# Another order of calls on four engines, and of the PSUM work banks, in a fused convolution and attention kernel

### What is the reference?

```python
# block 0
perceived = depthwise_conv3x3(x) + b_perc            # 128 -> 384 channels
hid = gelu(perceived @ w_up1 + b_up1)                # 384 -> 256
h = x + hid @ w_up2 + b_up2                          # 256 -> 128
q, k, v = split(h @ w_qkv + b_qkv)
h = h + local_attention_3x3(q, k, v)
# block 1
xn = group_norm(h, 8 groups) * gamma + beta
q, k, v = xn @ Wq + bq, xn @ Wk + bk, xn @ Wv + bv
attn = softmax(q @ k.T / sqrt(128))                  # 1024 x 1024 for each image
out = xn + (attn @ v) @ Wp + bp
```

### What was edited?

The calls in the fill, turn and drain programs of TensorE, ScalarE and VectorE, and in the fill and drain programs of GpSimd, stand in another order. The plans of the work banks are rewritten to match. No call is added or left out, and SyncE's program, the operations and the buffers stay. The core of it (the plans, ScalarE's part and most of the rest are left out):

```diff
 # TensorE, fill
                 local_scores(0, 1)
-                v(0, 1)
                 conv(1, 4)
...
                 local_probs_t(0, 1)
+                v(0, 1)
                 local_probs_t(0, 2)
                 local_values(0, 0)
                 local_probs_t(0, 3)
+                up2(1, 0)
                 local_values(0, 1)
-                up2(1, 0)
+                v(1, 0)
                 group_moments(0)
+                q(1, 0)
                 k(1, 0)
-                q(1, 0)
 # TensorE, turn
                 scores(a, 1)
+                local_scores(b, 0)
                 scores(a, 2)
-                local_scores(b, 0)
+                local_scores(b, 1)
                 conv(c, 0)
-                local_scores(b, 1)
                 scores(a, 3)
                 local_scores(b, 2)
+                local_probs_t(b, 0)
+                scores(a, 4)
+                local_scores(b, 3)
                 conv(c, 1)
-                scores(a, 4)
-                local_probs_t(b, 0)
-                local_scores(b, 3)
+                local_probs_t(b, 1)
                 conv(c, 2)
-                local_probs_t(b, 1)
                 conv(c, 3)
+                scores(a, 5)
                 local_probs_t(b, 2)
                 conv(c, 4)
-                scores(a, 5)
-                scores(a, 6)
                 conv(c, 5)
                 local_probs_t(b, 3)
                 local_values(b, 0)
+                scores(a, 6)
+                scores(a, 7)
                 local_values(b, 1)
                 values(a, 0)
-                scores(a, 7)
                 group_moments(b)
                 up2(c, 0)
                 values(a, 1)
                 k(c, 0)
                 v(c, 0)
+                kk(b, 0)
                 output_projection(a, 0)
+                values(a, 2)
                 qq(b, 0)
-                kk(b, 0)
-                values(a, 2)
+                kk(b, 1)
                 up2(c, 1)
-                kk(b, 1)
                 q(c, 0)
+                scores(b, 0)
+                qq(b, 1)
                 v(c, 1)
-                qq(b, 1)
-                scores(b, 0)
                 k(c, 1)
 # TensorE, drain
                 kk(B - 1, 1)
+                qq(B - 1, 1)
                 scores(B - 1, 0)
                 scores(B - 1, 1)
-                qq(B - 1, 1)
+                values(B - 2, 2)
                 scores(B - 1, 2)
                 scores(B - 1, 3)
-                values(B - 2, 2)
+                vv(B - 1, 0)
                 scores(B - 1, 4)
                 values(B - 2, 3)
+                vv(B - 1, 1)
                 scores(B - 1, 5)
-                vv(B - 1, 0)
                 output_projection(B - 2, 1)
-                vv(B - 1, 1)
+                scores(B - 1, 6)
                 values(B - 1, 0)
-                scores(B - 1, 6)
                 scores(B - 1, 7)
 # GpSimd, fill
                 transform(0)
-                clear_second()
                 t_lo_part(0, 0)
...
                 t_lo_part(1, 0)
+                clear_second()
...
-                inverse_deviation(0)
                 h_lo_half(1, 0)
                 g_lo_part(1, 3)
+                inverse_deviation(0)
```

More of the change, by code:

```diff
@@ L749, in fill_program @@
                 local_probs_t(0, 3)
+                up2(1, 0)
                 local_values(0, 1)
-                up2(1, 0)
+                v(1, 0)
                 group_moments(0)
+                q(1, 0)
                 k(1, 0)
-                q(1, 0)
                 up2(1, 1)
                 vv(0, 0)
+                vv(0, 1)
                 kk(0, 0)
                 qq(0, 0)
+                qq(0, 1)
                 kk(0, 1)
-                qq(0, 1)
                 k(1, 1)
-                vv(0, 1)
+                q(1, 1)
+                local_scores(1, 0)
                 scores(0, 0)
-                local_scores(1, 0)
+                local_scores(1, 1)
                 scores(0, 1)
-                local_scores(1, 1)
-                q(1, 1)
-                v(1, 0)
+                v(1, 1)
                 scores(0, 2)
+                local_scores(1, 2)
                 conv(2, 0)
+                conv(2, 1)
+                local_probs_t(1, 0)
                 scores(0, 3)
-                local_scores(1, 2)
-                conv(2, 1)
                 local_scores(1, 3)
-                local_probs_t(1, 0)
+                local_probs_t(1, 1)
                 conv(2, 2)
                 conv(2, 3)
-                local_probs_t(1, 1)
+                conv(2, 4)
                 scores(0, 4)
+                local_probs_t(1, 2)
                 scores(0, 5)
-                local_probs_t(1, 2)
-                conv(2, 4)
-                v(1, 1)
                 conv(2, 5)
@@ L791, in fill_program @@
                 group_moments(1)
+                scores(0, 7)
+                up2(2, 0)
                 values(0, 1)
-                up2(2, 0)
                 kk(1, 0)
                 qq(1, 0)
+                output_projection(0, 0)
                 v(2, 0)
-                output_projection(0, 0)
+                up2(2, 1)
+                q(2, 0)
                 kk(1, 1)
-                up2(2, 1)
+                v(2, 1)
+                k(2, 0)
+                values(0, 2)
                 qq(1, 1)
-                values(0, 2)
-                q(2, 0)
-                k(2, 0)
+                q(2, 1)
+                scores(1, 0)
                 vv(1, 0)
-                scores(1, 0)
-                v(2, 1)
                 values(0, 3)
+                vv(1, 1)
                 k(2, 1)
-                vv(1, 1)
-                q(2, 1)
                 output_projection(0, 1)
@@ L865, in drain_program @@
                 scores(B - 3, 2)
+                local_scores(B - 2, 2)
+                scores(B - 3, 3)
                 conv(B - 1, 0)
-                scores(B - 3, 3)
-                local_scores(B - 2, 2)
+                conv(B - 1, 1)
                 local_probs_t(B - 2, 0)
+                scores(B - 3, 4)
                 local_scores(B - 2, 3)
-                scores(B - 3, 4)
-                conv(B - 1, 1)
+                local_probs_t(B - 2, 1)
                 conv(B - 1, 2)
@@ L874, in drain_program @@
                 conv(B - 1, 3)
-                local_probs_t(B - 2, 1)
+                local_probs_t(B - 2, 2)
                 scores(B - 3, 5)
                 conv(B - 1, 4)
-                local_probs_t(B - 2, 2)
+                local_probs_t(B - 2, 3)
+                scores(B - 3, 6)
                 conv(B - 1, 5)
-                scores(B - 3, 6)
                 local_values(B - 2, 0)
-                local_probs_t(B - 2, 3)
+                local_values(B - 2, 1)
+                scores(B - 3, 7)
@@ L883, in drain_program @@
                 values(B - 3, 0)
-                local_values(B - 2, 1)
+                group_moments(B - 2)
                 up2(B - 1, 0)
-                scores(B - 3, 7)
-                group_moments(B - 2)
-                v(B - 1, 0)
                 values(B - 3, 1)
+                q(B - 1, 0)
+                k(B - 1, 0)
                 up2(B - 1, 1)
+                kk(B - 2, 0)
                 qq(B - 2, 0)
-                kk(B - 2, 0)
-                k(B - 1, 0)
+                qq(B - 2, 1)
@@ L894, in drain_program @@
                 kk(B - 2, 1)
-                qq(B - 2, 1)
-                q(B - 1, 0)
+                k(B - 1, 1)
                 output_projection(B - 3, 0)
                 scores(B - 2, 0)
-                k(B - 1, 1)
+                local_scores(B - 1, 0)
+                local_scores(B - 1, 1)
                 scores(B - 2, 1)
-                local_scores(B - 1, 0)
+                q(B - 1, 1)
                 scores(B - 2, 2)
-                local_scores(B - 1, 1)
-                q(B - 1, 1)
@@ L905, in drain_program @@
                 values(B - 3, 2)
+                local_scores(B - 1, 2)
+                v(B - 1, 0)
+                local_probs_t(B - 1, 0)
+                local_scores(B - 1, 3)
                 scores(B - 2, 3)
-                local_probs_t(B - 1, 0)
-                local_scores(B - 1, 2)
-                local_scores(B - 1, 3)
+                local_probs_t(B - 1, 1)
+                values(B - 3, 3)
                 scores(B - 2, 4)
-                values(B - 3, 3)
-                local_probs_t(B - 1, 1)
@@ L947, in drain_program @@
                 probs_t(B - 1, 6)
+                values(B - 1, 2)
+                probs_t(B - 1, 7)
                 output_projection(B - 1, 0)
-                probs_t(B - 1, 7)
-                values(B - 1, 2)
                 values(B - 1, 3)
@@ L1144, in fill_program @@
                 wc_hi_unit(5)
+                t_hi_part(0, 0)
+                w2_hi_part()
+                t_hi_part(0, 1)
                 wc_hi_unit(0)
                 wc_hi_unit(1)
-                t_hi_part(0, 0)
-                w_vp_part()
```

(341 more changed lines are left out.)

107 lines of the change are left out of this document (45 added, 62 removed), and 53 rows, old and new, of tables (BANK_PLAN, DRAIN_PLAN, FILL_PLAN).

### Where does the old version spend its time?

One profiled execution on the slowest core, in us unless ns is written; L12 is line 12 of the kernel. 1 busy time (PEld: TensorE's weight loads), 2 busy tenths in 40 slices (PEclk: granted clock), 3 DMA queues, 4 the chain that ended last, 5 costly groups with the idle time before them and its releaser, 6 DMA issues.

```text
span 989.0 us, 18581 instructions
## 1 busy us (share of the span) xinstructions
PE 952.2 (96%) x5572; PEld 850.5 (86%) x5572; DVE 810.4 (82%) x1594; ACT 619.2 (63%) x1252; POOL 367.7 (37%) x334
## 2 busy tenths in 40 slices
PE   4988999999999999999999999999999999999987
PEld 4876888989898998989899898989989898988776
DVE  6775888989887998988799798879989887888862
ACT  2575666757577675757767575776757577667442
POOL 4536134351614435161443516144351614531101
PEclk9997999999999999999999999999999999999999
DMA  5100673646566364656636465663746566356763
GB/s 98 22 1 1 192 178 121 189 123 200 139 201 180 121 186 123 196 138 201 179 123 184 125 195 138 201 180 125 183 126 193 138 201 180 118 170 191 220 217 96
DMA packets 170305, 150.71 MB, mean 152 GB/s; under 512 B 71584, under 2 KB 154016, under 8 KB 170272
## 3 DMA queue, kind: packets, MB, share of 16 engines
q1 hardware_dynamic: 169424, 149.90, 52.8%
q10 hardware_dynamic: 848, 0.39, 0.2%
HBM read 75.82 MB, written 74.45 MB: 152 GB/s over the span
## 4 chain that ended last, share of the span: by engine, by line
PE 89%; DVE 3%; issue 3%; DMA 2%; ACT 1%; POOL 1%; SPq 0%; DVEq 0%; ACTq 0%
PE work L690 21%; PE work L523 11%; PE work L524 11%; PE work L525 11%; PE work L618 4%; PE work L596 4%; PE ps_s L523 3%; PE ps_s L525 3%; PE ps_t L523 3%; PE ps_s L524 3%; PE ps_t L524 3%; PE work L659 3%; PE ps_t L525 3%; PE work L582 3%; DMA e_by_keys<-e_blocks 2%
## 5 line engine op out<-in xcount | busy, mean ns | idle before, releaser
L690 PE MATMUL work<-et,vv_t 128*128 128x256 f32 x1024 | 232.5, 380 | 0.7 <-issue 0.7
L690 PEld LDWEIGHTS work<-et,vv_t 128*128 128x128 f32 x1024 | 192.7, 190 | 28.1 <-issue 0.9
L1424 POOL TENSOR_TENSOR g_lo<-u,g_hi 128x512 fp32r<-128x512 f32 x60 | 76.3, 1291 | 328.4 <-ACT g_hi L989 328.3
L523 PE MATMUL work<-t_lo,wc_hi 128*128 128x256 f32 x576 | 171.2, 297 | 1.9 <-DVE nm L1771 1.2
L525 PE MATMUL work<-t_hi,wc_hi 128*128 128x256 f32 x576 | 162.6, 282 | 0.0
L524 PE MATMUL work<-t_hi,wc_lo 128*128 128x256 f32 x576 | 162.1, 281 | 0.0
L1856 DVE STREAM_TRANSPOSE et<-e_by_keys 128x1024 f32<-128x1024 f32 x126 | 155.2, 1233 | 7.7 <-DMA e_by_keys<-e_blocks 7.6
L523 PEld LDWEIGHTS work<-t_lo,wc_hi 128*128 128x128 f32 x576 | 109.3, 190 | 3.4 <-issue 1.6
L1091 ACT ACTIVATE a_all<-work 128x256 f32<-128x256 f32 x64 | 40.6, 635 | 112.5 <-PE work L690 112.4
L524 PEld LDWEIGHTS work<-t_hi,wc_lo 128*128 128x128 f32 x576 | 109.8, 191 | 0.7
L525 PEld LDWEIGHTS work<-t_hi,wc_hi 128*128 128x128 f32 x576 | 109.0, 189 | 0.0
(11 more groups left out here) (185 smaller groups left out, 2289.8 us busy)
## 6 DMA issues: line engine op xcount, KB each, us to landing
e_blocks<-e SPq DMA_DIRECT2D x126, 512.0 KB, 3.2
e_by_keys<-e_blocks SPq DMA_DIRECT2D x126, 512.0 KB, 4.5
x_in<-in_x SPq DMA_DIRECT2D x64, 128.0 KB, 5.1
out<-r_tok SPq DMA_DIRECT2D x32, 256.0 KB, 3.0
w_up_t<-in_L_conv_w_up SPq DMA_DIRECT2D x1, 384.0 KB, 3.9
const<-in_const ACTq DMA_DIRECT2D x1, 166.0 KB, 4.8
y<-in_L_conv_w_up ACTq DMA_DIRECT2D x1, 128.0 KB, 4.7
y<-in_L_conv_w_qkv SPq DMA_DIRECT2D x1, 128.0 KB, 4.7
```

The source lines that it names most:

```text
L523: te.matmul(dst, wh, xl, start=first, stop=False)
L690: mm = te.matmul(bank("pv", j, n)[:, 0:256], vv_t[:, kt, :], et[:, kt, pixels_], start=kt == 0, stop=kt == TILES - 1)
L1424: return pool.tensor_tensor(dst, full, hi, ALU.subtract)
```

### What were the times without the change?

| | |
|---|---|
| median of 3 runs | 989.47 us (989.25 to 991.61) |
| profiled execution, its time and span | 990.74 us, 989.0 us |
| TensorE (PE) busy | 952.2 us, 96% |
| VectorE (DVE) busy | 810.4 us, 82% |
| ScalarE (ACT) busy | 619.2 us, 63% |
| GpSimd (POOL) busy | 367.7 us, 37% |
| DMA through SyncE's queue | 149.9 MB, 52.8% of 16 engines |
| TensorE on the chain that ended last | 89% |

### What happened to the run time?

New time over old: 0.9913, so faster.

| | before | changed |
|---|---|---|
| median | 990.09 us (4 runs, 989.25 to 991.61) | 981.49 us (4 runs, 980.19 to 983.49) |
| ratio, 95% interval | | 0.9913 [0.9891, 0.9935] |
| profiled execution, its time and span | 990.74 us, 989.0 us | 981.67 us, 979.9 us |
| TensorE busy, matmuls | 952.2 us, 5572 | 948.8 us, 5572 |
| VectorE busy, instructions | 810.4 us, 1594 | 785.1 us, 1594 |

The changed kernel is 8.6 us faster. Where the time went is read by cutting both executions at the same two calls: TensorE's scores(1, 1), with which turn 1 begins, and values(12, 3), near the end of turn 12. First the busy time by stretch of the kernel before (fill, loop, drain; columns as in the earlier trace rows), then of the changed kernel.

The account below looks back on a forecast made before the run. TensorE was taken to bound the kernel, so the loop would stay; 3.0 us from the fill and 1.5 us from the drain gave 989.5 - 3.0 - 1.5 = 985 us, range 979 to 991.5.

Parts of the forecast that it names:

- The term for the fill: Fill, 50 to 100 us: TensorE's idle 4.4 + 3.7 us and some 4.5 us at half clock shrink by 3 us.
- three helps: Fill: calls between local transposes and values, memsets behind first t_lo parts, h_lo(1, 0) before the group variance wait; together 3 us.
- the memsets there: Fill: clear_second's memsets move behind the first t_lo parts; no size of its own, within the 3 us.
- The loop: Twelve turns: stay where they are, since TensorE is busy throughout and reordering can't shorten a turn without idle time.
- The feared wait at scores(b, 0): Loop, scores(b, 0) after kk(b, 1): 0.6 us more in each of twelve turns, giving 993 us; slower by over 0.3% 0.20.
- The drain: 920 to 950 us, TensorE idle 3.9 us: qq(B - 1, 1) earlier and vv transposes spread out save 1.5 us.

### Why was the prediction right in direction and half in size?

- **The main cause is the fill.** With the new fill alone the kernel took 982.93 us beside 988.92 us (ratio 0.9933, whole change 0.9913, intervals overlapping); by the traces of the whole change the first turn begins at 150.3 us rather than 156.8. The prediction named the fill and the right stretch, image 0's local attention and group norm.
- **The term for the fill was too small.** It was set to 3 us and is 6.0 us by time; the traces place the first turn 6.5 us earlier with the whole change and 7.8 us with the fill alone. The rows of the kernel before showed 8.1 us of idle time from 50 to 100 us and 4.5 us lost at half clock, and the step from these to 3 us had no sum. Of the stretch from the first local to the first global scores, 3.0 us came from the clock (an estimate), 1.9 us from less idle time, and 1.7 us had been won before it began, where the prediction didn't look. Clock and waits hang together: TensorE's 512-column matmuls start 0.43 us apart at 1.2 GHz and 0.23 at 2.4, so where the clock falls behind a wait, the wait is paid for again. The Trainium skill, "TensorE: Matmul & The Clock Gate", section "What's actually happening", lists 1.2 and 2.4 GHz as an idle and a busy state of the array's clock; the trace agrees, with 0.43 against 0.23 us.
- **Which piece does it: none alone.** Moving GpSimd's wait for image 0's group variance behind image 1's h_lo was held to be one of three helps. With that order alone put back, the changed kernel took 986.0 us (ratio 0.9961 rather than 0.9913): TensorE waited 2.61 us for h_lo and then ran at half clock. But moving the same call, with up2(1, 0) and its VectorE half, in the kernel before brought nothing (ratio 1.001): the wait for h_lo became one of 1.70 us for g_lo and one of 2.07 us for the moments. The calls put between the local transposes and values were another help, and one of them was tested by itself. With v(0, 1) back at its early place the changed kernel took 984.12 us (ratio 0.9944); TensorE was idle for 3.52 us in one piece and the clock fell. By its interval, [0.9924, 0.9964], this loss is not shown by time; its trace places it at 1.7 us.
- **The first part of the fill helped in a way that was not forecast.** The prediction named only the memsets there, which move behind the first t_lo parts, and gave no mechanism. With the old first part on ScalarE, VectorE and GpSimd, memsets included, the kernel took 983.78 us (ratio 0.994 [0.9923, 0.9957], again overlapping; by the trace 1.8 us lost): there VectorE's two-input operations ran beside GpSimd's tensor operations and took 2.36 us a pair rather than 1.29, TensorE waited 1.98 us for a bank, and the clock fell behind that wait. The Trainium skill, "SBUF — State Buffer", section "SBUF: two separate sides", says that a VectorE operation with two SBUF inputs and a GpSimd operation that reads SBUF take a shared pair of ports one after the other; the trace agrees, since beside memsets, which read nothing, the pair took 1.29 us. How much of this part is the memsets alone was not tried.
- **The loop was right.** It was forecast to stay, since TensorE had no idle time in it: 686.44 us before, 686.11 after. The feared wait at scores(b, 0) did not come; TensorE waits for nothing between turn 1 and turn 12.
- **The drain was wrong.** 1.5 us were taken for it, from 3.9 us of idle time between 920 and 950 us. With the new drain alone the kernel was not faster (991.01 us beside 988.92, ratio 1.0019), and by eight traces the old drain takes 143.7 to 145.8 us and the new one 143.5 to 145.7. In the two executions without half clock but for the end, one of each, both take 143.70 us and TensorE is idle for 12.57 and 12.54 us: the new calls in the gaps moved the idle time and did not shorten it. TensorE's longest wait there is for ScalarE's exponentials in both (2.3 and 2.4 us). What makes the new drain alone 2 us slower by time is open.
- **Luck in the sum.** The 1.5 us that the drain didn't bring make up for half of what the fill's term lacked, so 985 us lies closer to 981.5 than the reasoning does.

### What carries over to other kernels?

Where one engine is busy all through the loop, as TensorE is here, look for what a new order can win in the fill and the drain; there, add to each wait of TensorE what it costs at the lower clock behind it (here 3.0 us of clock beside 1.9 us of waits). Look in each engine's in-order list for a call that waits for one image's long chain ahead of a call that another image needs at once, and expect to move its whole chain on every engine, since moving part of it here only renamed the wait (3.7 us for one input became 1.7 and 2.1 us for two others). Before a difference of 2 us in the drain is put down to a change, look whether one and the same drain varies as much between executions, and compare executions with the same granted clock.

### What did the runs show of the hardware that was not expected?

VectorE is busy for 25 us less (785.1 in place of 810.4 us) with the same 1594 instructions. The largest part, 14.5 us, is one line of two-input operations that no longer runs beside GpSimd's tensor operations: its 30 instructions took 31.7 us before and 17.2 us after. VectorE and GpSimd of the kernel before, then of the changed one, in the same turn:

```profile
446.51 2.18 DVE L1622 SCALAR_TENSOR_TENSOR t_f<-d 128x256 f32<-128x256 f32 x2
...
446.72 4.25 POOL L1424 TENSOR_TENSOR t_lo<-t_f,t_hi 128x512 fp32r<-128x512 f32 x3 [1.26 <-ACT t_hi L963]
```

```profile
439.56 1.15 DVE L1621 SCALAR_TENSOR_TENSOR t_f<-d 128x256 f32<-128x256 f32 x2
...
440.66 3.79 POOL L1423 TENSOR_TENSOR t_lo<-t_f,t_hi 128x512 fp32r<-128x512 f32 x3 [1.54 <-ACT t_hi L962]
```

Both engines gain (2.18 to 1.15 us, 4.25 to 3.79 us), and the turn stays at 57.6 us, as TensorE bounds it.
